# Stacks of q and k parts, and of the maxima, written by SBUF-to-SBUF transfers in place of DRAM images

## The edit

The DRAM images go. SP copies each group of heads of each part straight from the feature partitions of `q_parts` or `k_parts` to 16 rows of the stack, twelve 64 KB transfers for each of two groups, `(0, 4), (4, 8)`; the high parts go to two places. So that the 64 features of a group and half lie on 64 neighbouring partitions in the order row, head, the columns of the q and k weights (and their biases) are laid out anew on the host. The maxima go from `m_parts` to the four rows by four transfers of 8 KB. The waits of ScalarE on `img_written` and `m_written` become waits on the stacks' own semaphores; the order of SP's step and the slots of the projections and their copies change.

```diff
@@ -35,9 +35,9 @@
 HALF_ROWS = PARTS * HEAD
 STACK_ROWS = 2 * HALF_ROWS
 MAX_ROWS = STACK_ROWS + 4
-IMG_WRITES = 16 * 2 * PARTS
-STACK_READS = 16 * 4
-STACK_PARTS = ((0, 2), (2, 5), (5, 8))
+STACK_PARTS = ((0, 4), (4, 8))
+STACK_WRITES = 16 * 2 * 2 * PARTS
+M_WRITES = 16 * 2 * 2
 GROUPS = 4
 SHIFT = 6
 WEIGH_AFTER = 5
@@ -48,8 +48,8 @@
     "dve_residual": 6, "dve_norm": 5, "pool_rstd": 13, "dve_norm_out": (13, 14, 15), "pe_hidden": (10, 10, 11, 12),
     "act_relu": (9, 9, 11, 11), "pe_ffn_out": (13, 13, 14, 14), "dve_ffn_residual": (13, 14), "pe_turn_max": 2,
     "act_max_hi": 1, "dve_max_lo": 2, "act_hand_over": 4, "dve_allow": 12, "pe_count": 3, "dve_masks": (3, 4, 6),
-    "pe_q": 4, "dve_take_q": 4, "act_part_q": 5, "pool_lo_q": 8, "pe_k": 6, "act_take_k": 6, "act_part_k": 7,
-    "pool_lo_k": 8, "pe_v": 10, "dve_take_v": 10, "act_x_hi": 0, "pool_x_lo": 0,
+    "pe_q": 6, "dve_take_q": 6, "act_part_q": 7, "pool_lo_q": 8, "pe_k": 8, "act_take_k": 8, "act_part_k": 9,
+    "pool_lo_k": 8, "pe_v": 11, "dve_take_v": 11, "act_x_hi": 0, "pool_x_lo": 0,
 }
 SCALE = HEAD ** -0.5
 BIG = 1.0e30
@@ -144,6 +144,12 @@
 
 def head_of(slot):
     return slot // 2 + (slot % 2) * PAIRS
+
+
+def features():
+
+    return [(t * PAIRS + first + j) * HEAD + r
+            for t in range(HALVES) for first, end in STACK_PARTS for r in range(HEAD) for j in range(end - first)]
 
 
 def build(nc, t):
@@ -230,19 +236,14 @@
 
 
         x_wait = nc.dram_tensor("x_wait", [UNITS, WIDTH, TOKENS], F32).ap()
-        q_img = nc.dram_tensor("q_img", [2, PARTS, HEAD, PAIRS, HALVES, TOKENS], F32).ap()
-        k_img = nc.dram_tensor("k_img", [2, PARTS, HEAD, PAIRS, HALVES, TOKENS], F32).ap()
-        m_img = nc.dram_tensor("m_img", [2, 2, 2, PAIRS, TOKENS], F32).ap()
-
 
         first_in, signs_in, wo_in = sem("first_in"), sem("signs_in"), sem("wo_in")
         late_in, ffn_in = sem("late_in"), sem("ffn_in")
         w_hi, w_lo_first, w_lo, x_hi, x_lo = sem("w_hi"), sem("w_lo_first"), sem("w_lo"), sem("x_hi"), sem("x_lo")
         const_set, signs_set, k_zeroed = sem("const_set"), sem("signs_set"), sem2("k_zeroed")
         in_ready, mask_ready = sem2("in_ready"), sem2("mask_ready")
-        img_written = sem2("img_written")
         stack_ready = [sem2(f"stack_ready_{g}_") for g in range(len(STACK_PARTS))]
-        m_written, m_ready = sem2("m_written"), sem2("m_ready")
+        m_ready = sem2("m_ready")
         res_ready, stored = sem2("res_ready"), sem2("stored")
         count_mm, q_mm, k_mm, v_mm = sem("count_mm"), sem("q_mm"), sem("k_mm"), sem("v_mm")
         m_turned, s_mm, t_mm, pv_mm = sem("m_turned"), sem("s_mm"), sem("t_mm"), sem("pv_mm")
@@ -313,54 +314,38 @@
                     sp.dma_start(raw[:, o], t[f"mask{a.stage}"][a.batch, o].rearrange("(t p) q -> p t q", p=P)
                                  ).then_inc(mask_ready[a.p], 16)
 
-            def write_stacks(a):
-
-                for ready in stack_ready:
-                    landed(sp, ready, a, STACK_READS, back=1)
-                    apart(sp, sp_passed)
-
-                for parts, img, part, places, done in ((q_parts, q_img, 0, (0, 1), q_hi), (q_parts, q_img, 1, (2,), q_lo),
-                                                       (k_parts, k_img, 0, (0, 2), k_hi), (k_parts, k_img, 1, (1,), k_lo)):
-                    reached(sp, done, a, 1, 1)
-                    apart(sp, sp_passed)
-                    for c in places:
-                        sp.dma_start(img[a.p, c].rearrange("r j t q -> j r (t q)"),
-                                     parts[:, part].bitcast(F32).rearrange("p t q -> p (t q)")
-                                     ).then_inc(img_written[a.p], 16)
-
-            def read_stacks(a, g):
-
-                landed(sp, img_written, a, IMG_WRITES)
-                apart(sp, sp_passed)
+            def write_stacks(a, g):
+
                 if a.u_min < 2 and g == 0:
                     sp.wait_ge(k_zeroed[a.p], 1)
                 first, end = STACK_PARTS[g]
                 reached(sp, t_mm, a, HEADS, 2 * end, back=2)
                 apart(sp, sp_passed)
-                j = slice(first, end)
-                sem_ = stack_ready[g][a.p]
-                for half in range(2):
-                    rows = slice(half * HALF_ROWS, (half + 1) * HALF_ROWS)
-                    heads = slice(half * PAIRS + first, half * PAIRS + end)
-                    for stack, img in ((k_stack[a.p][rows, heads, :], k_img), (q_stack[a.p][rows, j, :], q_img)):
-                        sp.dma_start(stack.bitcast(F32), img[a.p][:, :, j, half, :].rearrange("c r j q -> (c r) j q")
-                                     ).then_inc(sem_, 16)
+                features_ = slice(first * HEAD, end * HEAD)
+                for parts, stack, part, places, done in ((q_parts, q_stack, 0, (0, 1), q_hi), (q_parts, q_stack, 1, (2,), q_lo),
+                                                         (k_parts, k_stack, 0, (0, 2), k_hi), (k_parts, k_stack, 1, (1,), k_lo)):
+                    reached(sp, done, a, 1, 1)
+                    apart(sp, sp_passed)
+                    for half in range(2):
+                        heads = half * PAIRS if stack is k_stack else 0
+                        for c in places:
+                            rows = half * HALF_ROWS + c * HEAD
+                            sp.dma_start(stack[a.p][rows:rows + HEAD, heads + first:heads + end, :].bitcast(F32),
+                                         parts[features_, part, half, :].bitcast(F32)
+                                         ).then_inc(stack_ready[g][a.p], 16)
 
             def pass_max(c):
 
-                landed(sp, m_ready, c, 16, back=1)
-                apart(sp, sp_passed)
                 reached(sp, m_lo, c, 1, 1)
-                apart(sp, sp_passed)
-                for half in range(2):
-                    sp.dma_start(m_img[c.p, half].rearrange("c j q -> j c q"),
-                                 m_parts[half * PAIRS:(half + 1) * PAIRS].bitcast(F32)).then_inc(m_written[c.p], 16)
-                landed(sp, m_written, c, 32)
                 apart(sp, sp_passed)
                 reached(sp, t_mm, c, HEADS, HEADS, back=2)
                 apart(sp, sp_passed)
-                sp.dma_start(q_stack[c.p][STACK_ROWS:MAX_ROWS].bitcast(F32),
-                             m_img[c.p].rearrange("t c j q -> (t c) j q")).then_inc(m_ready[c.p], 16)
+                for part in range(2):
+                    for half in range(2):
+                        row = STACK_ROWS + 2 * half + part
+                        sp.dma_start(q_stack[c.p][row:row + 1].bitcast(F32),
+                                     m_parts[half * PAIRS:(half + 1) * PAIRS, part].bitcast(F32)
+                                     ).then_inc(m_ready[c.p], 16)
 
             def load_res(d):
                 landed(sp, stored, d, 16, back=1)
@@ -381,21 +366,18 @@
                                  ).then_inc(stored[d.p], 16)
 
             def step(a_next, a, b, c, c_before, d):
-                if b.valid:
-                    read_stacks(b, 1)
-                if a_next.valid and a_next.u_min >= 2:
-                    load(a_next)
                 if d.valid:
                     load_res(d)
                 if c.valid:
                     pass_max(c)
+                if b.valid:
+                    write_stacks(b, 1)
+                if a_next.valid and a_next.u_min >= 2:
+                    load(a_next)
                 if a_next.valid:
                     load_mask(a_next)
-                if b.valid:
-                    read_stacks(b, 2)
                 if a.valid:
-                    write_stacks(a)
-                    read_stacks(a, 0)
+                    write_stacks(a, 0)
                 if d.valid:
                     store(d)
 

...
@@ scores, scores_less_max, written_before, max_hi
-                        landed(pe, stack_ready[g], b, STACK_READS)
+                        landed(pe, stack_ready[g], b, STACK_WRITES)
...
-                    landed(pe, m_ready, c, 16)
+                    landed(pe, m_ready, c, M_WRITES)
...
-                landed(act, img_written, before, IMG_WRITES)
+                    for ready in stack_ready:
+                        landed(act, ready, before, STACK_WRITES)
...
-                    landed(act, m_written, before, 32)
+                    landed(act, m_ready, before, M_WRITES)
...
@@ kernel(**inputs)
+    by_part = np.array(features())
...
+            ins[f"w{c}{s}"] = w[:, by_part] if c in "qk" else w
```

More of the change, by code:

```diff
@@ L1085 @@
         "gamma": a["L1_xattn_gamma"][None], "beta": a["L1_xattn_beta"][None],
-        "cols": np.concatenate([columns(a[f"L0_xattn_{s}b{c}"]) for s in "sc" for c in "qko"], axis=1),
+        "cols": np.concatenate([columns(a[f"L0_xattn_{s}b{c}"][slice(None) if c == "o" else by_part])
+                                for s in "sc" for c in "qko"], axis=1),
         "ident": np.eye(P, dtype=np.float32),
@@ L1093 @@
     for c in "qkvo":
```

(5 more changed lines are left out.)

## What the kernel has to compute

```python
# x: 8 batches x 256 tokens x 256 features; 16 heads of 16
def mha(xq, xkv, Wq, bq, Wk, bk, Wv, bv, Wo, bo, mask, h):
    q = (xq @ Wq + bq).reshape(b, lq, h, dk).transpose(0, 2, 1, 3)
    k = (xkv @ Wk + bk).reshape(b, -1, h, dk).transpose(0, 2, 1, 3)
    v = (xkv @ Wv + bv).reshape(b, -1, h, dk).transpose(0, 2, 1, 3)
    scores = jnp.einsum('bhqd,bhkd->bhqk', q, k) / jnp.sqrt(jnp.float32(dk))
    scores = jnp.where(mask, scores, jnp.float32(-1000000000.0))
    prob = jax.nn.softmax(scores, axis=-1)
    out = jnp.einsum('bhqk,bhkd->bhqd', prob, v)
    return out.transpose(0, 2, 1, 3).reshape(b, lq, d) @ Wo + bo

x = x + mha(x, x, sW..., mask0)             # stage 0
x = x + mha(x, ctx, cW..., mask1)           # stage 1
x = x + relu(x @ W1 + b1) @ W2 + b2         # stage 1, hidden width 1024
out = layernorm(mha(x, ctx, W_Q, W_K, W_V, W_O, mask2) + x) * gamma + beta   # stage 2, no biases
```

## Baseline

| | |
|---|---|
| median of 3 runs | 832.59 us (826.08 to 833.5) |
| span of the profiled execution | 829.1 us |
| TensorE (PE) busy | 738.0 us, 89% |
| VectorE (DVE) busy | 508.0 us, 61% |
| ScalarE (ACT) busy | 387.6 us, 47% |
| GpSimd (POOL) busy | 150.9 us, 18% |
| granted TensorE clock, 40 to 80 us / 80 to 120 us | 0.79 / 0.81 |
| granted clock, 160 to 200 / 200 to 240 / 280 to 320 us | 0.96 / 0.91 / 0.96 |
| granted clock, 320 to 800 us | 1.00 |
| moved by DMA | 113.10 MB, mean 136 GB/s |
| DMA queue of SP | 99,936 packets, 44.1% of 16 engines' span |

### One profiled run, no edit

One profiled execution on the slowest core, in us unless ns is written; L12 is line 12 of the kernel. 1 busy time (PEld: TensorE's weight loads), 2 busy tenths in 40 slices (PEclk: granted clock), 3 DMA queues, 4 the chain that ended last, 5 costly groups with the idle time before them and its releaser, 6 DMA issues.

```text
span 829.1 us, 18349 instructions
## 1 busy us (share of the span) xinstructions
PE 738.0 (89%) x5568; PEld 602.2 (73%) x5568; DVE 508.0 (61%) x2089; ACT 387.6 (47%) x764; POOL 150.9 (18%) x208
## 2 busy tenths in 40 slices
PE   2468949989799899999999999999999999999973
PEld 2356837877687677788888888888888877877752
DVE  5276827877667777737373645455464688777532
ACT  1424625565445555535353535444443555544630
POOL 3111501141211111202021111111010223230111
PEclk9969969999989999999999999999999999999995
DMA  3645654545665546625162535343352556554001
GB/s 101 168 139 156 171 164 145 164 131 174 198 190 167 182 132 181 162 83 158 68 177 65 174 88 161 84 150 109 122 141 90 167 159 185 174 150 130 30 26 38
DMA packets 103314, 113.10 MB, mean 136 GB/s; under 512 B 17296, under 2 KB 83856, under 8 KB 103152
## 3 DMA queue, kind: packets, MB, share of 16 engines
q1 hardware_dynamic: 99936, 106.73, 44.1%
q10 hardware_dynamic: 2464, 3.08, 1.2%
q0 software_dynamic: 848, 2.50, 0.8%
HBM read 67.45 MB, written 44.83 MB: 135 GB/s over the span
## 4 chain that ended last, share of the span: by engine, by line
PE 67%; DMA 15%; SPq 5%; DVE 4%; issue 4%; ACT 3%; POOL 2%; ACTq 0%; DVEq 0%; POOLq 0%
PE ps_a L436 12%; DMA k_img<-k_parts 10%; PE ps_s L470 9%; PE ps_t L498 7%; PE ps_t L496 7%; PE ps_o L513 7%; PE ps_d L581 7%; PE ps_d L570 7%; DMA q_stack<-q_img 4%; PE ps_d L545 3%; SPq L327 3%; SPq L346 2%; PE ps_d L552 2%; PE ps_d L532 1%; PE ps_d L524 1%
## 5 line engine op out<-in xcount | busy, mean ns | idle before, releaser
L713 DVE CUSTOM_DVE_ANT_0 ps_s<-ps_s,bias 128x256 f32<-128x256 f32 x768 | 305.8, 449 | 130.6 <-PE ps_s L470 130.3
L896 ACT ACTIVATE probs<-ps_t 128x512 f32<-128x512 f32 x384 | 226.0, 598 | 253.7 <-PE ps_t L498 248.8
L498 PE MATMUL ps_t<-q_stack,k_stack 100*128 100x256 f32 x768 | 229.7, 383 | 0.0
L470 PE MATMUL ps_s<-k_stack,q_stack 96*128 96x256 f32 x768 | 181.2, 321 | 51.4 <-DMA q_stack<-q_img 46.3
L470 PEld LDWEIGHTS ps_s<-k_stack,q_stack 96*128 96x128 f32 x768 | 125.8, 200 | 81.7 <-DMA q_stack<-q_img 29.7
L498 PEld LDWEIGHTS ps_t<-q_stack,k_stack 100*128 100x128 f32 x768 | 154.1, 201 | 10.4
L496 PE MATMUL ps_t<-bias_c,ident 128*128 128x512 bf16 x384 | 152.6, 397 | 1.1 <-ACT probs L896 1.0
L713 DVE DVE_READ_ACCUMULATOR2_ANT mx<- 128x1 f32 x768 | 107.4, 140 | 0.0
L513 PE MATMUL ps_o<-probs,v_c 128*32 128x256 f32 x1536 | 102.8, 385 | 0.0
L988 POOL TENSOR_TENSOR xq_parts<-xq,xq_parts 128x512 fp32r<-128x512 f32 x24 | 30.5, 1271 | 293.7 <-ACT xq_parts L856 248.1
L993 POOL TENSOR_TENSOR q_parts<-qf,q_parts 128x512 fp32r<-128x512 f32 x24 | 30.5, 1271 | 218.2 <-ACT q_parts L861 218.2
(11 more groups left out here) (96 smaller groups left out, 832.7 us busy)
## 6 DMA issues: line engine op xcount, KB each, us to landing
q_img<-q_parts SPq DMA_DIRECT2D x72, 256.0 KB
k_img<-k_parts SPq DMA_DIRECT2D x72, 256.0 KB
k_stack<-k_img SPq DMA_DIRECT2D x96, 144.0 KB, 3.1
q_stack<-q_img SPq DMA_DIRECT2D x96, 144.0 KB, 3.3
k_stack<-k_img SPq DMA_DIRECT2D x48, 96.0 KB, 2.3
q_stack<-q_img SPq DMA_DIRECT2D x48, 96.0 KB, 2.3
x_wait<-res SPq DMA_DIRECT2D x16, 256.0 KB, 2.1
xq<-x_wait SPq DMA_DIRECT2D x16, 256.0 KB, 3.4
```

What stands on the lines that cost most here:

```text
L470: last = mm(ps_s[slot % 2][:, q * TOKENS:(q + 1) * TOKENS], q_stack[b.p][0:STACK_ROWS, slot // 2, q * P:(q + 1) * P], k_stack[b.p][0:STACK ...
L498: last = mm(ps_t[slot % 2][:, k * TOKENS:(k + 1) * TOKENS], k_stack[c.p][0:MAX_ROWS, head_of(slot), k * P:(k + 1) * P], q_stack[c.p][0:MAX ...
L713: nc.vector.tensor_tensor_reduce(at, at, bias[b.p][:, q], 1.0, -HUGE, ALU.add, ALU.max, mx[b.p][:, q, h:h + 1]).then_inc(max_set, 1)
L896: nc.scalar.activation(probs[:, slot // 4 % 2, slot % 4], ps_t[slot % 2][:], ACT.Exp, scale=SCALE).then_inc(exp_done, 1)
```

## A guess before measuring

The prediction took PE's waits for late-released stack groups as the limit. Slot 0 +5 us, slot 8 +7, fill -7 and clock -9 summed to -4, giving 828 us, range 804 to 852.

## Measured

Slower: a run takes 22.8% more time than it did.

The changed kernel takes 1021.62 us (median of 4 runs, 1016.23 to 1024.21) against 833.05 us for the kernel before in the same measurement: a ratio of 1.228, 95% interval 1.223 to 1.234. It is slower by 188 us.

The account below looks back on a forecast made before the run.

Parts of the forecast that it names:

- What bounds the kernel: At slot 0, group 0's first transfer waits for slot 7's second scores in slot 13, only three slots ahead of use.
- the price of an issue: In each group's copies to the stack, twelve issues at about 0.4 us and a landing make about 7.3 us.
- The landing of 2.4 us: After the twelve issues of a group, the landing was put at 2.4 us.
- The wait at slot 0: Group 0, stages 0 and 2: 3.2 us of PE wait in 16 steps, 51 us against 46, so +5.
- The wait at slot 8: Group 1, released in slot 5: about even with 7.2 us of PE work, +0.3 us in 24 steps, +7.
- The clock: First 320 us: shorter longest waits and half the DMA bytes should hold the granted clock up, -9 us.
- The feed-forward steps: Stage 1: the feed-forward matmuls were to hide the wait for group 0.
- the fill: Start of the kernel: the first unit loses its image write of 7.20 us, -7 us.
- The rival that the prediction named: Writing 16 rows at a time drains slower than issue; each group takes 9 us, about 855 us; no separate chance given.

## Looking back

### Why the prediction was wrong

The prediction was 828 us, in a range of 804 to 852; the kernel took 1021.6. A group of the stacks is released when TensorE (PE) has taken the last second scores that read it, two units before, and it must have landed by its slot of use: slot 0 of 16 for group 0, slot 8 for group 1. **The main cause: each group of the stacks now takes twelve transfers that one queue issues one behind another, 0.59 us each, after a release that comes late, so that 9.6 us or more pass from release to landing; PE waits about 6 us for it at slot 0 and about 3 at slot 8.** Waits for the stacks rose from 46.3 to 166.5 us, and with them PE's time at the low clock: its busy time for the same matmuls rose from 738.0 to 809.4 us, while the mean granted clock fell from 0.959 to 0.877. Together that is 191.6 of the 191.9 us by which the span grew. Against the prediction's sum, the waits at slot 0 cost 98 us where it had 51, those at slot 8 cost 68 where it had 7, and the clock cost 71 where it was to give back 9.

- *What bounds the kernel.* The prediction named the right limit: the span from the release of the stack (the second scores of the unit two before) to the landing of the last of twelve transfers, less the work that PE has between. With as many transfers and bytes, but the border between the groups at the third head pair in place of the fourth, which moves release and use, the time rose to 1087.1 us, within 1070 to 1110 as forecast from this rule.
- *The step that failed first: the price of an issue.* "Twelve issues at about 0.4 us" came from reads of DRAM images, 0.43 us. A copy from SBUF to the stack is issued in 0.59 us, with 0.05 between, so twelve took 7.0 to 7.1 us (8.0 where one took 1.12), not 5. The landing of 2.4 us was right. With half the transfers for the same bytes the kernel took 883.2 us, and with the k transfers issued by ScalarE 909.2 us. The trace before had no such copy of this shape, and its transfers out of SBUF had several prices (count, min/median/max in ns):

```profile
L327 SPq DMA_DIRECT2D q_img<-q_parts x72: 575/582/894, 18.7 to 739.3; - x72
L327 SPq DMA_DIRECT2D k_img<-k_parts x72: 576/1150/1591, 22.6 to 743.2; - x72
L380 SPq DMA_DIRECT2D x_wait<-res x16: 394/409/552, 142.7 to 645.3; - x16
```

  The image writes read the same tiles as the new copies, and 0.58 us would have been near; but the store of `res`, which also reads SBUF and moves as many bytes, takes 0.41. So neither the source nor the bytes alone set the price, and no run here shows what does.
- *The wait at slot 0.* Forecast 3.2 us, 51 in all; measured about 6, 98 in all. The 2.3 us missing in the issues went into each wait in full, and PE's work between release and use was 3.7 us (309.89 to 313.58 in the trace after) where 4.1 was taken. It was a difference of two near numbers, and the range took no account of that.
- *The wait at slot 8.* Forecast 0.3 us in 24 steps; measured 2.6 to 2.7 in the feed-forward steps and 1.8 to 3.6 in most others. The 7.2 us of PE's work between release and use were right (488.24 to 495.41 us in the trace after), the 7.3 us of the transfers weren't (9.7 there, and 10.6 in a group where one issue took 1.12 us).
- *The clock.* Forecast a gain of 9 us, since the longest waits were to get shorter and the DMA bytes to be halved (all traffic fell by a third, from 113.10 to 74.58 MB). In fact two waits in each step leave PE at the low level again and again: the granted clock was 0.80 to 0.84 in every 40 us between 120 and 440 us, where it had been 0.91 to 1.00, and PE's busy time grew by 71.4 us. This is the largest single miss, 80 us, and it goes with the waits: with half the transfers the waits fell to 65.4 us and the mean granted clock rose from 0.877 to 0.941, where it was 0.959 before.
- *What held.* The feed-forward steps hide the wait at slot 0, and the fill got shorter by the image write: the first scores start at 28.2 us, 6.6 earlier (forecast 7).
- *The rival that the prediction named*, slow draining into 16 rows, isn't the main cause. With a quarter of the bytes in the same transfers the kernel still took 969.4 us, with issues of 0.59 us. Bytes have a share: each landing got 0.8 us shorter, and the time 52 us. The Trainium skill ("SBUF — State Buffer", Door 1: The DMA port swizzle) gives 104 GB/s, measured at 1 MiB, for a transfer to partitions 0 to 15, by which 64 KB would take about 0.6 us and the 48 KB taken away about 0.5, an estimate; no run here measured that rate, and the landing fell by 0.8 us. The prediction also added this rival up wrongly: 5 us in 16 steps and 1.5 us in 24 are 116 us of waits, 58 more than the 58 it forecast, so about 886 us and not 855. The upper end of its range, 852, covered neither.
- *The borders of the groups.* The kernel before with two groups of four pairs, DRAM images and its old order took 875.4 us, 43 more than with three groups: the first group of two pairs landed after 2.40 us where one of four took 4.21, and it is released sooner. The change gave that up, since finer groups would multiply its transfers. How much of the 188 us would be left if twelve transfers cost nothing to issue wasn't tried; the run with half of them, at 883.2 us, is the nearest.
- *What wasn't put back.* The slots of the q, k and v projections and the order of SP's step came with the change, and no run of the changed kernel restores them. In the steps read they held nothing up: SP's first issue came 0.15 to 0.17 us after the release (310.06 after 309.89, 488.39 after 488.24).

### What to carry to other kernels

When a path through DRAM is replaced by direct copies, count the issues on the critical path before the bytes: here copies of half the bytes cost twelve serial issues of 0.59 us in place of four of 0.43, and the kernel went from 833 to 1022 us. Take an issue's price from a transfer with the same source, destination and shape; where the trace has none, take the dearest that is near (0.58 us here) and widen the range. If a wait is the difference of two near times, reckon what a third more on one of them does in every step (7.3 us became 9.7 here), with the slower TensorE that follows each wait. A double-buffered tile sets a release as well as a use: write down for each group both slots and the work between them, since that, not the step's length, is what the copies must fit into.

### What the runs showed of the hardware

- The issue of a copy from `q_parts` or `k_parts` to the stacks took 0.54 to 0.59 us (median) for 16, 64 and 128 KB, and that of the 8 KB copies of the maxima 0.65; reads of DRAM images into the stacks took 0.35 to 0.44 us. Stores from SBUF to DRAM of 256 KB took 0.41 us (`res`), 0.58 (image of q) and 1.15 (image of k).
- Short waits are followed by a stretch at the low level. This is the changed kernel's chain of waits after 3.58 us of idle time at slot 8 (start, us, what):

```profile
338.94 0.50 PE ps_s L452 x2
339.44 0.23 PE ps_t L478
...
341.36 0.53 PE ps_t L478
341.89 0.43 PE ps_t L480 x2
342.32 2.15 PE ps_a L418 x12
344.47 0.23 PE ps_s L452 x2
```

  The bias matmul (L478) takes 0.23 us at first, then 0.53; the scores (L452), 0.50 us after the wait, take 0.23 at 344.47. The granted clock was 1.00 from 338.9 to 340.2 us, 0.50 from 340.6 to 343.8 and 1.00 after 344.4; the two levels are 2.4 and 1.2 GHz. After the 6.16 us of idle time at slot 0 it was 0.50 from the first matmul (319.7 to 323.0). The Trainium skill ("TensorE: Matmul & The Clock Gate", Part 1) tells that activity releases the throttle and that idle time sets it again, which agrees with these rows.
- The median landing grew from 2.6 to about 4 us when two queues issued the same 64 KB transfers at once (4.1 for SP's, 3.9 for ScalarE's), so part of what the second queue saves in issue time is given back there.
